# Layer 1 of a two-layer kernel: dispatch weights normalised with the slots on partitions

**Profiler page.** One profiled execution on the slowest core, in us unless ns is written; L12 is line 12 of the kernel. 1 busy time (PEld: TensorE's weight loads), 2 busy tenths in 40 slices (PEclk: granted clock), 3 DMA queues, 4 the chain that ended last, 5 costly groups with the idle time before them and its releaser, 6 DMA issues.

```text
span 696.7 us, 14722 instructions
## 1 busy us (share of the span) xinstructions
PE 618.3 (89%) x3979; PEld 500.4 (72%) x3980; DVE 467.6 (67%) x1567; ACT 361.4 (52%) x803; POOL 267.8 (38%) x546
## 2 busy tenths in 40 slices
PE   4488998889662999999788999999999999999995
PEld 3376777777551999999545677777777777787773
DVE  3889999899524355545336677777787777777642
ACT  2478887798631444444112545544455545554552
POOL 1325667676545211111244334433444434332201
PEclk9699999999785899999999899999999999999999
DMA  5081112111014677676000000000000000000000
GB/s 147 21 246 54 53 62 71 55 47 58 27 47 143 228 238 244 230 234 210 23 16 8 8 16 11 11 11 15 15 15 15 15 15 8 9 15 8 8 8 16
DMA packets 39170, 46.73 MB, mean 67 GB/s; under 512 B 5152, under 2 KB 30816, under 8 KB 39136
## 3 DMA queue, kind: packets, MB, share of 16 engines
q1 hardware_dynamic: 35232, 39.24, 18.0%
q0 software_dynamic: 3328, 6.82, 3.2%
q10 hardware_dynamic: 576, 0.26, 0.1%
HBM read 34.58 MB, written 7.80 MB: 61 GB/s over the span
## 4 chain that ended last, share of the span: by engine, by line
PE 40%; DVE 8%; issue 2%; POOL 1%; ACT 1%; DMA 0%; DVEq 0%; POOLq 0%; ACTq 0%
PE banks L1547 8%; PE banks L1553 5%; PE banks L1669 5%; PE banks L1682 5%; PE banks L1581 4%; PE banks L1567 3%; DVE token_peak L1928 2%; PE banks L1529 2%; PE banks L1647 1%; PE banks L1613 1%; PE banks L1675 1%; PE banks L1541 1%; DVE moments_e L1836 1%; PE banks L1603 1%; PE banks L1573 1%
## 5 line engine op out<-in xcount | busy, mean ns | idle before, releaser
L463 PE MATMUL banks<-xg_cols,w 128*128 128x128 f32 x624 | 78.2, 280 | 0.3 <-ACT xg_cols L497 0.3
L463 PEld LDWEIGHTS banks<-xg_cols,w 128*128 128x128 f32 x624 | 74.9, 197 | 0.6 <-issue 0.6
L490 ACT ACTIVATE gate<-banks,b_cols 128x128 f32<-128x128 f32 x156 | 44.5, 368 | 58.1 <-PE banks L463 58.1
L522 DVE SCALAR_TENSOR_TENSOR hidden<-banks,b_cols,gate 128x128 f32<-128x128 f32 x156 | 44.0, 344 | 44.5 <-ACT gate L490 35.2
L1553 PE MATMUL banks<-ffn_w,act_cols 128*128 128x128 f32 x512 | 66.2, 279 | 0.7 <-ACT act_cols L1704 0.7
L1553 PEld LDWEIGHTS banks<-ffn_w,act_cols 128*128 128x128 f32 x512 | 60.7, 192 | 7.9 <-issue 6.4
L1547 PE MATMUL banks<-slots_cols,ffn_w 128*128 128x512 f32 x128 | 64.2, 607 | 0.8 <-ACT slots_cols L1719 0.8
L548 POOL DMA_DIRECT2D xg<-sorted_x x40 | 21.8, 546 | 80.5 <-PE banks L472 59.4
L1704 ACT ACTIVATE act_cols<-banks 128x512 f32<-128x512 f32 x64 | 38.2, 597 | 27.4 <-PE banks L1547 27.4
L1770 POOL TENSOR_TENSOR rstd_b<-mean_var_b,eps 128x2 f32<-128x2 f32 x16 | 3.1, 195 | 105.5 <-DVE mean_var_b L1839 105.5
L718 PE MATMUL banks<-key_in,cm_wk 128*128 128x256 f32 x128 | 37.0, 417 | 5.6 <-DVE key_in L1127 5.5
(11 more groups left out here) (249 smaller groups left out, 1541.9 us busy)
## 6 DMA issues: line engine op xcount, KB each, us to landing
w<-w_dram SPq DMA_DIRECT2D x39, 512.0 KB, 3.9
xg<-sorted_x POOLq DMA_DIRECT2D x40, 64.0 KB, 3.5
sorted_y<-y_rows SPq DMA_DIRECT2D x39, 64.0 KB, 2.9
x_in_rows<-x_dram SPq DMA_DIRECT2D x16, 128.0 KB, 2.1
x_res<-x_dram SPq DMA_DIRECT2D x16, 128.0 KB, 2.1
xa<-normed SPq DMA_DIRECT2D x16, 128.0 KB, 2.0
out_dram<-final SPq DMA_DIRECT2D x16, 128.0 KB, 1.8
stage<-normed SPq DMA_DIRECT2D x14, 128.0 KB, 2.1
```

Of the source, the lines that this page charges most:

```text
L463: last = pe.matmul(bank(u, k, c * P, (c + 1) * P), w1[parity][u][:, lo:lo + P], xg_cols[u][:, :], start=True, stop=True)
L490: act.activation(gate[u][:, c, :], bank(u, 2, c * P, (c + 1) * P), ACT.Sigmoid, bias=b1_cols[:, bass.ds(e1 * GC + XC + c, 1)]).then_inc(ga ...
L522: last = dve.scalar_tensor_tensor(hidden[u][:, c, :], bank(u, 1, c * P, (c + 1) * P), b1_cols[:, bass.ds(e1 * GC + c, 1)], gate[u][:, c, : ...
```

**Starting point.**

| what | before |
|---|---|
| time, median of 3 runs (lowest to highest) | 697.42 us (695.82 to 698.05) |
| profiled execution: its time; its span | 698.37 us; 696.7 us |
| mean granted clock of TensorE, whole span | 0.955 |
| busy: PE; VectorE (DVE); ScalarE (ACT); GpSimd (POOL) | 618.3; 467.6; 361.4; 267.8 us |
| stretch 460 to 660 us (layer 1): PE; DVE; ACT; POOL | 198.29; 152.26; 101.36; 75.29 us of 200 |
| granted clock in that stretch | 1.00 |
| from the slots product (L1669) of one step to that of the next, chain of waits (519.85, 539.71) | 19.86 us |
| turning the divided slots (L1573), four transposes | 0.60 us |
| turning the chunk peaks (L1592), one transpose | 0.22 us |
| the ones product for the token peaks (L1675), four matmuls | 0.61 us |
| end of the output projection (L1640); start of the turn of `q_rows` (L1529), both on PE | 536.52; 530.79 us |

**Task.**

```python
xn = rms_norm(x, gamma_x)
se = rms_norm(slot_embeds, gamma_slot)
logits = jnp.einsum('bsd,etd->bset', xn, se)
dispatch = jax.nn.softmax(logits, axis=1)
slots = jnp.einsum('bsd,bset->betd', xn, dispatch)
h = jax.nn.gelu(slots @ w1, approximate=False)
processed = h @ w2
combine = jax.nn.softmax(logits.reshape(b, s, e * t), axis=-1)
out = jnp.einsum('bnd,bsn->bsd', processed.reshape(b, e * t, d), combine)
```

**Change tried.**

- The logits are copied to SBUF negated (`minus_logits`), with the minimum over the tokens taken on the way (`minus_top`). ScalarE exponentiates them there, slots on partitions, four chunks of 256, and takes the sums over tokens as it goes. VectorE takes the reciprocals and multiplies, two chunks at a time (`normalised_shares`). TensorE turns these shares (eight transposes in the place of the eight that turned the logits), and ScalarE copies them to `dispatch`.
- The shift of the dispatch logits by a product of ones, its diagonal operand `slot_shift` and the transpose of `slot_peak` are gone. The peak per token comes from the minimum over the four chunks (two VectorE operations), two bf16 transposes and a reduce of 256 values in the place of one of 1024.
- The slots product has `xn` as weights and `dispatch` as 512 columns: two matmuls that give the slots with features on partitions. The division of the slots, their four transposes and the 129th column of `xn` are gone; ScalarE's copy to `slots_cols` reads the product itself.
- Order. On PE the token-peak transpose is followed directly by the ones product for combine, the turning of the shares, the combining product of B, and the slots product last. On VectorE the sums and norms of E stand at the start of the step and early in it; the shares are multiplied in two halves, the second between A's statistics and `token_shift`. The copy to `processed` moves from VectorE to ScalarE. On GpSimd E's reciprocal root stands ahead of A's first.

The declarations of buffers and semaphores follow from this and are left out.

```diff
@@ -1557,9 +1558,7 @@
         pe.wait_ge(S["xn_ready"][uf], nf * NT + NT)
-        if b:
-            pe.wait_ge(S["slots_n_ready"][ub], nb + 1)
-        turn(banks[:, 4, :], xn, uf, "xn_turned")
+        turn(banks[:, 5, :], xn, uf, "xn_turned")
     if a:
@@ -1567,17 +1566,11 @@
         last.then_inc(S["qk_ready"][ua], 1)
-    if b:
-        pe.wait_ge(S["slots_n_ready"][ub], nb + 1)
-        for s in range(SC):
-            last = pe.transpose(banks[:, 6, s * P:(s + 1) * P], slots_n[ub][:, s, :], ident)
-        last.then_inc(S["slots_turned"][ub], 1)
     if f:
...
         for s in range(SC):
             last = pe.matmul(by_slot(s), slot_cols[:, s * P:(s + 1) * P], xn_cols[uf][:, :],
@@ -1585,16 +1578,9 @@
         pe.wait_ge(mix_read, nb * 2 + ub + 1)
-        hidden_chunks((0, 1))
-    if f:
-        keep_busy(1)
-        pe.wait_ge(S["slot_peak_ready"][uf], nf * 2 + uf + 1)
-        pe.transpose(peak_turned[0:SC, :], slot_peak[uf][:, :], ident_bf[:, :]
-                     ).then_inc(S["slot_peak_turned"][uf], 1)
-    if b:
-        hidden_chunks((2,))
+        hidden_chunks((0, 1, 2))
     if a:
-        keep_busy(2 if f else 4)
+        keep_busy(3 if f else 4)
         pe.wait_ge(S["q_rows_ready"][ua], na * NT + NT)
@@ -1614,16 +1600,6 @@
         last.then_inc(S["att_ready"][ua], 1)
-    if f:
-        pe.wait_ge(S["slot_shift_ready"][uf], nf * 2 + uf + 1)
-        pe.wait_ge(S["slot_logits_ready"][uf], nf * SC + SC)
-        for j in range(NT):
-            for s in range(SC):
-                last = pe.matmul(banks[:, 4 + j, s * P:(s + 1) * P],
-                                 slot_logits[uf][:, s, j * P:(j + 1) * P], ident,
-                                 is_transpose=True, start=(s == 0), stop=False,
-                                 skip_group_check=True)
-        last.then_inc(S["by_token_ready"][uf], 1)
     if b:
@@ -1633,6 +1609,14 @@
         process((1,))
+    if f:
+        pe.wait_ge(S["chunk_peak_ready"][uf], nf * 2 + uf + 1)
+        for j in range(NT):
+            last = pe.transpose(peak_turned[:, j * P:(j + 1) * P],
+                                chunk_peak[uf][:, j * P:(j + 1) * P], ident_bf[:, :])
+        last.then_inc(S["chunk_peak_turned"][uf], 1)
+    if b:
+        process((2,))
     if a:
@@ -1641,40 +1625,30 @@
         last.then_inc(S["wout_ready"][ua], 1)
-    if f:
-        pe.wait_ge(S["token_peak_ready"][uf], nf + 1)
-        for j in range(NT):
-            last = pe.matmul(banks[:, 4 + j, :], ones_bf[0:SC, :],
-                             slot_shift[uf][:, :, :].rearrange("c s p -> c (s p)"),
-                             start=False, stop=True, skip_group_check=True)
-        last.then_inc(S["by_token_shifted"][uf], 1)
     if b:
-        process((2, 3)).then_inc(S["proc_ready"][ub], 1)
+        process((3,)).then_inc(S["proc_ready"][ub], 1)
     ue, ne = at(2)
...
     if f:
-        if a:
-            pe.wait_ge(wout_read, na * 2 + ua + 2)
-        else:
-            pe.wait_ge(wout_read, SEQ + 1)
+        pe.wait_ge(S["token_peak_ready"][uf], nf + 1)
         pe.transpose(token_turned[0:NT, :], token_peak[uf][:, :], ident_bf[:, :]
                      ).then_inc(S["token_peak_turned"][uf], 1)
-        pe.wait_ge(S["dispatch_ready"][uf], nf * NT + NT)
-        for s in range(SC):
-            dst = banks[:, 4 + s // 2, P + (s % 2) * N129:P + (s % 2 + 1) * N129]
-            for j in range(NT):
-                last = pe.matmul(dst, dispatch[uf][:, j, s * P:(s + 1) * P], xn[uf][:, j, :],
-                                 start=(j == 0), stop=(j == NT - 1))
-        last.then_inc(S["slots_ready"][uf], 1)
+    if f:
         pe.wait_ge(S["token_shift_ready"][uf], nf + 1)
...
         last.then_inc(S["by_slot_shifted"][uf], 1)
+        pe.wait_ge(S["shares_ready"][uf], nf * 2 + 2)
+        for j in range(NT):
+            for s in range(SC):
+                last = pe.transpose(banks[:, 4 + j, s * P:(s + 1) * P],
+                                    slot_exps[uf][:, s, j * P:(j + 1) * P], ident)
+        last.then_inc(S["shares_turned"][uf], 1)
     if b:
@@ -1683,6 +1657,12 @@
         last.then_inc(S["mix_ready"][ub], 1)
+    if f:
+        pe.wait_ge(S["dispatch_ready"][uf], nf * NT + NT)
+        for j in range(NT):
+            last = pe.matmul(banks[:, 4, :], xn[uf][:, j, :], dispatch[uf][:, j, :],
+                             start=(j == 0), stop=(j == NT - 1))
+        last.then_inc(S["slots_ready"][uf], 1)
@@ -1704,9 +1684,16 @@
+    def slot_exponentials(chunks):
+        for s in chunks:
+            act.wait_ge(S["minus_logits_ready"][uf], (nf * 2 + uf) * SC + s + 1)
+            act.activation(slot_exps[uf][:, s, :], minus_logits[uf][:, s, :], ACT.Exp,
+                           scale=-1.0, bias=minus_top[uf][:, s:s + 1], accum_out=slot_sums[uf][:, s:s + 1]
+                           ).then_inc(S["slot_exps_ready"][uf], 1)
     if f:
         act.wait_ge(S["xn_turned"][uf], nf * 2 + uf + 1)
-        act.activation(xn_cols[uf][:, :], banks[:, 4, 0:T], ACT.Identity, scale=gx_col[:, 0:1]
+        act.activation(xn_cols[uf][:, :], banks[:, 5, 0:T], ACT.Identity, scale=gx_col[:, 0:1]
                        ).then_inc(S["xn_cols_ready"][uf], 1)
@@ -1715,33 +1702,40 @@
     if b:
-        act.wait_ge(S["slots_turned"][ub], nb + 1)
-        act.activation(slots_cols[ub][:, :], banks[:, 6, :], ACT.Identity, scale=gx_col[:, 0:1]
-                       ).then_inc(S["slots_cols_ready"][ub], 1)
         gelus((0, 1, 2))
     if a:
         act.wait_ge(S["q_turned"][ua], na * 2 + ua + 1)
...
         gelus((3,))
+    if f:
+        slot_exponentials((0, 1))
     if a:
...
     if f:
-        act.wait_ge(S["by_token_shifted"][uf], nf + 1)
-        for j in range(NT):
-            act.activation(dispatch[uf][:, j, :], banks[:, 4 + j, :], ACT.Exp
-                           ).then_inc(S["dispatch_ready"][uf], 1)
+        slot_exponentials((2, 3))
+    if b:
+        act.wait_ge(S["proc_ready"][ub], nb + 1)
+        act.activation(processed[ub][:, :, 0:D], banks[:, 6, :].rearrange("p (s d) -> p s d", d=D), ACT.Copy
+                       ).then_inc(S["processed_ready"][ub], 1)
     if "E" in parts:
...
     if f:
+        act.wait_ge(S["shares_turned"][uf], nf * 2 + uf + 1)
+        for j in range(NT):
+            act.activation(dispatch[uf][:, j, :], banks[:, 4 + j, :], ACT.Copy
+                           ).then_inc(S["dispatch_ready"][uf], 1)
+    if f:
         act.wait_ge(S["by_slot_shifted"][uf], nf + 1)
...
                        ).then_inc(S["combine_ready"][uf], 1)
+        act.wait_ge(S["slots_ready"][uf], nf + 1)
+        act.activation(slots_cols[uf][:, :], banks[:, 4, :], ACT.Identity, scale=gx_col[:, 0:1]
+                       ).then_inc(S["slots_cols_ready"][uf], 1)
@@ -1789,8 +1784,6 @@
                            ).then_inc(S["qk_rms_ready"][ua], 1)
-    if "E" in parts and not a:
-        normal_e()
     if "G" in parts:
@@ -1800,8 +1793,6 @@
                            ALU.add).then_inc(S["kept"][u], 1)
-    if "E" in parts and a:
-        normal_e()
     if a:
@@ -1852,28 +1843,41 @@
     ca = Chain(dve, vec_a[ua], na, 7)
-    cf = Chain(dve, vec_f[uf], nf, 1)
+    cf = Chain(dve, vec_f[uf], nf, 3)
     cb = Chain(dve, vec_b[ub], nb, 5)
...
     ce = Chain(dve, vec_e[ue], ne, 3)
+    def normalised_shares(half):
+        chunks = slice(2 * half, 2 * half + 2)
+        dve.wait_ge(S["slot_exps_ready"][uf], nf * SC + 2 * half + 2)
+        cf.step(dve.reciprocal(slot_inv[uf][:, chunks], slot_sums[uf][:, chunks]))
+        cf.wait()
+        if half:
+            cf.close()
+        dve.tensor_tensor(slot_exps[uf][:, chunks, :], slot_exps[uf][:, chunks, :],
+                          slot_inv[uf][:, chunks].unsqueeze(2).to_broadcast([P, 2, T]), ALU.mult
+                          ).then_inc(S["shares_ready"][uf], 1)
     if "G" in parts:
         indices(*at(3))
+    if e:
+        dve.wait_ge(S["y_gathered"][ue], ne * 16 * NT + 16 * NT)
+        ce.step(dve.tensor_tensor(summed_e[ue][:, :, :], xa[:, tile_of(ue, ne), :],
+                                  y_got[ue][:, :, :], ALU.add))
+        ce.wait()
+        stats_of(ce, summed_e[ue], moments_e[ue], mean_var_e[ue], S["var_e"][ue])
+        ce.close()
     if a:
...
     if f:
         for s in range(SC):
             dve.wait_ge(S["by_slot_ready"][uf], nf * 2 + s // 2 + 1)
-            dve.tensor_scalar(slot_logits[uf][:, s, :], by_slot(s), 1.0, -3e38, ALU.mult, ALU.max,
-                              accum_out=slot_top[uf][:, s:s + 1]).then_inc(S["slot_logits_ready"][uf], 1)
-        dve.wait_ge(S["slot_logits_ready"][uf], nf * SC + SC)
-        dve.tensor_scalar(slot_peak[uf][:, :], slot_top[uf][:, :], -1.0, None, ALU.mult
-                          ).then_inc(S["slot_peak_ready"][uf], 1)
+            dve.tensor_scalar(minus_logits[uf][:, s, :], by_slot(s), -1.0, 3e38, ALU.mult, ALU.min,
+                              accum_out=minus_top[uf][:, s:s + 1]).then_inc(S["minus_logits_ready"][uf], 1)
```

(82 more changed lines are left out.)

**Effect.** Run time went up by 2.6%.

The changed kernel took 715.34 us (median of 4 runs, 714.47 to 716.04) beside 697.57 us for the kernel before (4 runs, one more than in the table above): a ratio of 1.0262, 95% interval 1.0245 to 1.0279, 17.8 us slower. The profiled execution took 715.42 us with a span of 713.7 us.

The account below looks back on a forecast made before the run. Layer 1 was taken as bound by TensorE (busy 198.29 of 200 us). 0.9 us more a step, some 13 us over 14 full steps, less 1 to 2 us at the ends, gave about 708 us, range 694 to 716.

Parts of the forecast that it names:

- The work saved: TensorE in each layer 1 step: 3.47 us of work goes out and 2.2 comes in, 1.3 us less per step.
- The wait for `token_shift`: TensorE ahead of the ones product: 2.9 us of VectorE work against about 1.4 of its own, a 1.5 us wait.
- The smaller waits: TensorE stands 0.4 us after `k_rows`, before turning `q_rows`, and about 0.3 us more around Gelu's last chunk and `att`.
- The steady step: Full steps of layer 1: waits of 2.2 us against 1.3 saved, 0.9 us more a step.
- the ends: Emptier steps at layer 1's start and end: 1 to 2 us off, as the shorter way to the slots helps.

**Why the prediction was right, and where it was not.**

The forecast was 708 us (694 to 716): slower, because TensorE would save 1.3 us of work a step and wait 2.2 us more. Measured were 715.34 us. Below, A is the attention part of a step, "the shares" are the dispatch weights normalised with slots on partitions, and `token_shift` is the operand of the product of ones ahead of combine.

**The main cause.** The kernel became 17.8 us slower (697.57 to 715.34) because its new order makes TensorE stand still for `token_shift`, 1.4 us in every step. TensorE waits for it right after about 1.3 us of work, where two microseconds of slots product used to lie between; VectorE makes it after A's sum, A's statistics and the second half of the shares, 2.6 us in all. With the shares and `token_shift` put ahead of A's sum on VectorE, and the turn of the token peaks ahead of the last quarter of the second product on TensorE, nothing added or left out, the same kernel took 691.75 us: 23.6 us less, and 0.6% faster than the kernel before in the same series (696.48), with no wait for `token_shift` in its trace. With the second half of the shares alone put ahead of A's sum it took 704.84 us, with the multiply of that half cut to 8 of 256 columns 705.50 us, and the wait was 0.78 and 0.87 us in place of 1.41.

**The work saved: right.** 1.3 us less TensorE work a step was forecast, from the slots product as 512 columns, the dropped product of ones and five dropped transposes, against two small ones. From the start of each piece to the start of the next, where no wait lies between, the pieces that went took 1.99 us (slots product), 0.53 (product of ones), 0.44 and 0.15 (transposes) in the kernel before, and those that came take 1.72 and 0.11: 1.3 us saved. The pieces beside them became a little shorter too, the combining product from 1.89 to 1.79 us. Added up in this way, a step holds 19.22 us of TensorE work before and 17.75 now: about 1.5 us less.

**The wait for `token_shift`: right.** 1.5 us was forecast, as 2.9 us of VectorE's work against 1.4 of TensorE's; measured were 1.41, as 2.6 against 1.26. Both sides came out shorter by about the same. The multiply priced at 0.69 us by the like operation of before took 0.73, and A's statistics kept their length (1.44 us from the start of the sum).

**The smaller waits: their idle time right in sum, the split off, their cost too small.** 0.4 us was forecast for `k_rows` and 0.3 around Gelu's last chunk and `att`, 0.7 in all. The `k_rows` wait came in every second step only, 0.2 us on average, and the waits for `kv_heads` and `att` were 0.25 and 0.24. But such a wait costs more than the idle time shown, because the matmul ahead of it no longer overlaps the next: from the start of the first quarter of the second product to the next piece, where `att` is waited for, it is 1.29 us, and from the start of the second quarter, where nothing is, 0.89. So 0.24 us of idle time cost 0.4. What the forecast also did not have is a reason for the longer VectorE operations: with the input norm moved early, GpSimd's `xb_bias` runs sooner and now meets `final`, whose mean went from 337 to 557 ns, while `kv_heads` went from 336 to 720 beside `x_kept`. With GpSimd's two additions held until `att` was written both were short again (341 and 232 ns), but the kernel only came to 712.60 us, as `chunk_peak` then took 843 ns in place of 425.

The Trainium skill, "SBUF — State Buffer", section "Who interferes with whom", says that VectorE and GpSimd share one pair of SBUF ports as an exclusive lock, that an operation of VectorE with two SBUF inputs meets a reading GpSimd operation there, as `tensor_scalar` in its two-port modes does, and that the loser blocks until the other is through. This case's traces agree: the two `tensor_scalar` operations, and `chunk_peak` with both inputs in SBUF, were longer where an addition of GpSimd ran beside them (720, 557 and 843 ns), and short where none did (232, 341 and 425).

**The steady step: right, with errors that cancel.** 2.2 us of waits against 1.3 of work saved gave 0.9 us a step; 20.60 against 19.71 us measured 0.9. What of these steps is not TensorE work by the sum above is the cost of waits: 2.85 us now, and 0.49 before, which the forecast put at nothing. So the waits cost 2.4 us more, and the work is 1.5 less. That the two errors left 0.9 standing is luck.

**The step that failed: the ends.** The forecast took 1 to 2 us off for the emptier steps at the start and the end of layer 1. They added instead. From layer 1's first filler matmul to the second `combine` the changed kernel took 69.13 us in place of 64.60, the step without input norm 21.02 in place of 19.29, and the one without attention 17.27 in place of 16.46: 7.0 us in all. Most of it is the same wait: 2.01 us in the first step that has it and 1.38 in the next, 1.64 in the step without input norm. With the order mended the start fell to 64.86 us and the step without input norm to 18.46, and the three together took 0.4 us more than in the kernel before. The granted clock was at its lower level in the start of both kernels and cost about the same: the slots product took 3.78 us in place of 1.88 and the product for q, k and v 2.31 in place of 1.46 in the changed kernel, 3.15 in place of 2.05 and 2.77 in place of 1.46 before. The step without attention stayed long with the order mended (17.39 us): its chain of waits leads from Gelu's last chunk through a table load of 1.28 us and four exponentials to the reciprocals and the multiplies, and there is no attention to fill TensorE meanwhile. In the kernel before the load ran while TensorE worked, and TensorE did not wait for what came behind it.

**Why 715 and not 708.** The forecast comes to about 11 us more than before. The profiled execution had 17.0: 11.9 in the 12 steady steps, where 0.9 each would make 10.8 and two spells of lower clock added about 2.2; 7.0 in the ends, where the forecast's own sum leaves about 0.3; and 1.9 less in layer 0, whose code is the same. That last is chance: layer 1 began at 337.60 us there, and at 339.33 in the kernel with GpSimd's additions held back, whose layer 0 is the same too.

**What to carry to other kernels.**

When instructions move between engines, count for each wait of the bottleneck engine two sums: its own work since the releasing piece, and what the other engine must do in its program's order before it releases. The difference is the wait, and here it was forecast within 0.1 us from rows of the trace of before. For what a wait costs, look at starts and not at idle time alone: here each small one cost some 0.15 us more than it showed. A change that saves work but loses time may need instructions put elsewhere rather than an undo: the same operations took 715.34 and 691.75 us. The first and last rounds of a software pipeline deserve their own sum: a wait that a new order brings stands there too, and here they held 7 of 17 us.

**What the hardware showed that was not expected.**

- A small VectorE operation can be stretched threefold by GpSimd: `kv_heads`, 128 x 16 values, took 232 ns with GpSimd's additions held back and 720 ns beside `x_kept`. Its length before, 336 ns on average (0.23 us in one step, 0.46 in another where it met `x_kept`), was already part of that.
- The granted clock fell twice in the later part of layer 1 in the profiled execution of the changed kernel, to 0.64 over 590 to 594 us and 0.57 over 652 to 656, while TensorE was busy 4.00 of 4.00 us. The kernel with the shares alone moved had one such spell (0.70 over 664 to 668 us), so had the one with GpSimd's additions held back (0.68 over 672 to 676); the kernel before, the reordered one and the one with the multiply cut had none between 392 and 684 us. Each of the four came within about 2 us after TensorE had stood 1.37 to 1.64 us for `token_shift`; most such waits were followed by none. The cause was not tested.
